# Graph attention and a mixture of experts: copies of a head issued later, weight splits and loads reordered, experts in four blocks of ten slots

**Trace summary.** The page is one execution under the profiler, slowest core; times in us unless marked ns, Lnnn a source line. Parts: engine busy times, 40 slices in busy tenths (PEclk is TensorE's granted clock), DMA queues, the critical chain, the costliest instruction groups (busy, mean ns, idle before and its releaser), DMA issues.

```text
span 1185.3 us, 31626 instructions
## 1 busy us (share of the span) xinstructions
PE 1065.9 (90%) x13144; PEld 811.7 (68%) x13144; DVE 854.9 (72%) x1491; ACT 702.4 (59%) x766; POOL 139.9 (12%) x179
## 2 busy tenths in 40 slices
PE   5795999999899999896857699999999999998997
PEld 4443899999899999873445466666566666665775
DVE  5555999989999899966878666666665656665464
ACT  3425998798988889844722155555555555554100
POOL 4000000000000000011100112121211212120640
PEclk9997999999999999998979799999999999998999
DMA  9903112141121122137662546666666766658651
GB/s 247 107 2 121 38 38 74 38 109 38 38 73 38 38 74 73 38 47 242 142 176 80 169 151 197 222 204 214 212 212 197 228 196 204 217 170 269 205 188 44
DMA packets 97862, 159.19 MB, mean 134 GB/s; under 512 B 38720, under 2 KB 38720, under 8 KB 95680
## 3 DMA queue, kind: packets, MB, share of 16 engines
q1 hardware_dynamic: 89520, 133.88, 34.8%
q0 software_dynamic: 8224, 23.60, 10.1%
HBM read 140.55 MB, written 21.10 MB: 136 GB/s over the span
## 4 chain that ended last, share of the span: by engine, by line
PE 44%; ACT 21%; issue 12%; DVE 11%; DMA 3%; POOL 0%; DVEq 0%; ACTq 0%; POOLq 0%
PE p_gate_up L1370 17%; ACT over L660 16%; PE p_expert_gate_up L1370 9%; PE p_down L1394 8%; PE p_expert_down L1370 5%; DVE own L762 2%; PE p_y L956 2%; DMA x_parts<-rows 2%; DVE g L693 1%; DVE pick L778 1%; PE p_x_turned L1404 1%; DVE pick L783 1%; DVE sums L740 1%; DVE even L747 1%; ACT sums L629 1%
## 5 line engine op out<-in xcount | busy, mean ns | idle before, releaser
L660 ACT ACTIVATE over<-a_row,neg_b 128x2048 int8<-128x2048 f32 x168 | 324.1, 1993 | 0.0
L1370 PE MATMUL p_gate_up<-x_parts,w_shared_parts 128*128 128x256 f16 (+1 forms) x2112 | 252.6, 278 | 14.7 <-DVE w_shared_parts L1066 10.3
L1370 PEld LDWEIGHTS p_gate_up<-x_parts,w_shared_parts 128*128 128x128 f16 x2112 | 209.2, 100 | 55.5 <-DVE w_shared_parts L1066 10.4
L855 PE MATMUL acc_later<-g,pick 128*128 128x132 f16 x2560 | 235.6, 221 | 1.8 <-DVE pick L778 1.8
L858 PE MATMUL acc_later<-g,mask 128*128 128x66 f16 x2560 | 235.1, 197 | 0.0
L855 PEld LDWEIGHTS acc_later<-g,pick 128*128 128x128 fp8e4 x2560 | 233.1, 99 | 2.0 <-DVE pick L778 2.0
L858 PEld LDWEIGHTS acc_later<-g,mask 128*128 128x128 fp8e4 x2560 | 232.9, 98 | 0.0
L855 PE MATMUL acc_first<-g,pick 128*128 128x132 f16 x1536 | 150.5, 223 | 36.0 <-DVE pick L778 28.1
L855 PEld LDWEIGHTS acc_first<-g,pick 128*128 128x128 fp8e4 x1536 | 141.3, 100 | 42.2 <-DVE pick L778 19.2
L858 PE MATMUL acc_first<-g,mask 128*128 128x66 f16 x1536 | 149.1, 198 | 0.0
L1529 ACT ACTIVATE silu<-p_gate_up 128x256 f32<-128x256 f32 x88 | 33.7, 383 | 184.2 <-PE p_gate_up L1370 184.2
(11 more groups left out here) (205 smaller groups left out, 1351.2 us busy)
## 6 DMA issues: line engine op xcount, KB each, us to landing
w_raw<-in_w_gate_up SPq DMA_DIRECT2D x43, 1024.0 KB, 5.9
w_raw<-in_w_down SPq DMA_DIRECT2D x42, 512.0 KB, 4.6
a_row<-a_rows SPq DMA_DIRECT2D x16, 1024.0 KB, 4.7
y_rows<-y_out SPq DMA_DIRECT2D x40, 256.0 KB, 5.1
w_raw<-in_w_shared SPq DMA_DIRECT2D x11, 768.0 KB, 5.8
x<-in_x SPq DMA_DIRECT2D x8, 1024.0 KB, 7.3
mask<-in_adj_t POOLq DMA_DIRECT2D x16, 256.0 KB, 20.2
xn_rows<-rows SPq DMA_DIRECT2D x16, 256.0 KB, 2.4
```

Source lines behind the costliest of these rows:

```text
L660: act.activation(over[o % OVER][:], a_row[h % 2][:], ACT.Sign, scale=-1.0, bias=keep["neg_b"][:, h * T + j:h * T + j + 1]).then_inc(over_r ...
L855: of_pick = pe.matmul(out, pick[j % RING][:, t * P:(t + 1) * P].bitcast(F8), operands[:, j, 0:2 * GW], start=(j == 0 and r == 0), stop=Fal ...
L1370: mm = pe.matmul(out_ap, lhs(a, c), rhs(b, c), start=(n == 0), stop=(n == 3 * count - 1))
```

**Timings so far.**

- median of 3 runs: 1186.91 us (1186.59 to 1189.12)
- the profiled execution's own time: 1187.13 us
- its span: 1185.3 us
- busy in the span: PE 1065.9 (90%), DVE 854.9 (72%), ACT 702.4 (59%), POOL 139.9 (12%)
- mean granted clock of the tensor engine: 0.965

**Computes.**

```python
# x: (2048, 512), adj: (2048, 2048) of 0 and 1; 16 heads of 32
def gnn(x, adj, W_seq, a1, a2, W_out, b_out):
    seq = (x @ W_seq).reshape(N, H, DH)
    scores = score1[:, :, None] + score2[:, None, :]      # seq . a1, seq . a2
    scores = leaky_relu(scores, 0.2) + (1.0 - adj) * -65500.0
    hidden = einsum('hij,jhd->ihd', softmax(scores), seq).reshape(N, D)
    return elu(hidden @ W_out + b_out)

def ffn(x, ...):                                          # 16 experts, top 2, FF 256; shared FF 1408
    shared = silu(x @ shared_w_gate.T) * (x @ shared_w_up.T) @ shared_w_down.T
    shared = shared * sigmoid(x @ shared_gate_w.T)
    rw, sel = top_k(softmax(x @ gate_w.T), 2);  rw = rw / rw.sum(-1)
    g, h = split(einsum('nd,edf->nef', x, w_gate_up), 2)
    return einsum('nef,efd,ne->nd', silu(g) * h, w_down, combine) + shared

x = x + gnn(layernorm(x), adj, ...)
x = x + ffn(layernorm(x), ...)
```

**Change tried.** In the heads, `HARD` has a period of four heads instead of two (ACT makes 172 sign patterns instead of 168, DVE 84 instead of 88), the last row tile of `acc_later` is copied and folded with the others instead of by instructions of its own, and `high_even` of head h - 2 is issued after the second sign of head h instead of at the end of head h - 1. In the projection there are four row buffers instead of two, the loads of x and of the shared weights are issued between the first rows' transpositions, and the splits of the first shared weights come after earlier tiles. In the last layer the experts run in blocks 2 to 5, ten slots in each, placed evenly over the 22 steps; the choice is cut into pieces that are spread over block 0 and block 1.

```diff
-HARD = [[2, 5, 7, 10, 12, 14], [2, 5, 8, 11, 14]]
+HARD = [[2, 5, 7, 10, 12, 14], [2, 5, 8, 11, 14], [2, 5, 8, 11, 14], [2, 5, 8, 11, 14]]
-COPY_LATER_AT, COPY_FIRST_AT, HIGH_AT = 2, 4, 6
-OPERAND_AT, LOW_EVEN_AT, FOLD_LATER_AT, FOLD_FIRST_AT, COUNTS_AT, LOW_AT = 1, 2, 4, 7, 8, 11
+HIGH_EVEN_AT, COPY_LATER_AT, COPY_FIRST_AT, HIGH_AT = 1, 2, 4, 6
+OPERAND_AT, FOLD_LATER_AT, LOW_EVEN_AT, FOLD_FIRST_AT, COUNTS_AT, LOW_AT = 1, 4, 5, 7, 8, 11
-SPLIT_AFTER = [7, 9, 11, 13]
+SPLIT_AFTER = [3, 5, 7, 9]
+LOW_SPLIT_AFTER = [7, 10]
+ROWS = 4
-PER_BLOCK = 8
-FEW = SLOTS - PER_BLOCK
-SLOT_BLOCKS = SLOTS // PER_BLOCK
+PER_BLOCK = 10
+FIRST_BLOCK = 2
+EXTRA_BLOCK = 6
+FEW = PER_BLOCK * (EXTRA_BLOCK - FIRST_BLOCK)
-CHOOSE_AT, RANKS_AT, EXPS_AT, COUNT_AT = 1, 1, 2, 3
-SHARES_AT = 9
-MARK_FROM = 6
+BEST_AT, RANKS_AT, EXPS_AT, COUNT_AT = 2, 6, 6, 8
+SHARES_AT = 10
+MARK_FROM = 2
...
@@ attention_heads, copy_later (fold_later alike)
-            act.activation(sums_later, half_of(later_banks, 1), ACT.Copy).then_inc(later_copied, 1)
-            act.activation(sums_last, last_half(1), ACT.Copy).then_inc(later_copied, 1)
+            act.activation(sums_later, half_of(acc_later, 1), ACT.Copy).then_inc(later_copied, 1)
@@ attention_heads, sync
-        load_x(2)
-        sp.wait_ge(heads_in[H // PER_GROUP - 1], 16)
-        sp.wait_ge(heads_in[H // PER_GROUP], 16)
-        load_x(3)
@@ attention_heads, scalar
+                if n == HIGH_EVEN_AT and h > 1:
+                    high_even(h - 2, all_tiles, h - 1)
                 if n == COPY_LATER_AT and h > 0:
                     copy_later(h - 1)
...
-            if h > 0:
-                high_even(h - 1, all_tiles, h)
+        high_even(H - 2, all_tiles, H - 1)
@@ output_projection, sync
         sp.wait_ge(projected, 1)
-        for f in range(4):
-            sp.dma_start(keep["s_raw"][f], io["w_shared"][f].rearrange("p a d -> p (a d)"))\
-              .then_inc(keep["w_in"][f], 16)
+        load_shared(0)
         for t in range(T):
-            q = t % 2
+            q = t % ROWS
             sp.wait_ge(row_low, t + 1)
             sp.dma_start_transpose(
                 out=x_parts[:, :, :, t * P:(t + 1) * P].rearrange("p r c m -> p (r c) m"),
-                in_=flat(rows[q][:])).then_inc(rows_in[q], 16)
-            sp.dma_start(dram["xn_rows"][t * P:(t + 1) * P, :], flat(rows[q][:])).then_inc(rows_saved[q], 16)
+                in_=flat(rows[q][:])).then_inc(rows_done[q], 16)
+            sp.dma_start(dram["xn_rows"][t * P:(t + 1) * P, :], flat(rows[q][:])).then_inc(rows_done[q], 16)
+            if t == 0:
+                load_x(2)
+            if t == 2:
+                load_x(3)
+            if t in (1, 3, 5):
+                load_shared((t + 1) // 2)
 
     def route(pe, t):
-        pe.wait_ge(rows_in[t % 2], 16 * (t // 2 + 1))
+        pe.wait_ge(rows_done[t % ROWS], 32 * (t // ROWS + 1))
@@ output_projection, vector, in the loop over t
-        for f in range(2):
-            dve.wait_ge(keep["w_high_ready"], f + 1)
-            ...
+            if t in LOW_SPLIT_AFTER:
+                low_shared(LOW_SPLIT_AFTER.index(t))
@@ feed_forward
     def places(i):
-        for g in range(3 * PER_BLOCK):
-            yield g // 3, g % 3, (steps[g] if g < len(steps) else None)
+        count = 3 * PER_BLOCK
+        for g in range(count):
+            before, after = g * len(steps) // count, (g + 1) * len(steps) // count
+            yield g // 3, g % 3, (steps[before] if after > before else None)
@@ feed_forward, vector, body
-                    if zero and f == CHOOSE_AT:
-                        choose()
+                    if zero and f == BEST_AT:
+                        first_logits()
+                    if zero and f in (BEST_AT, BEST_AT + 2):
+                        best((f - BEST_AT) // 2)
+                    if zero and f in (BEST_AT + 1, BEST_AT + 3):
+                        lowest((f - BEST_AT) // 2)
...
-                    if zero and f in (COUNT_AT + 2, COUNT_AT + 3):
-                        rows(f - COUNT_AT - 2)
-                    if zero and MARK_FROM <= f < MARK_TO:
+                    if one and f < 2:
+                        rows(f)
+                    if one and MARK_FROM <= f < MARK_TO:
                         mark(f)
```

More of the change, by code:

```diff
@@ L554, in soft_before @@
     def soft_before(h):
-        return sum(len(SOFT[k % 2]) for k in range(h))
+        return sum(len(SOFT[k % 4]) for k in range(h))
     def hard_before(h):
-        return sum(len(HARD[k % 2]) for k in range(h))
+        return sum(len(HARD[k % 4]) for k in range(h))
     def half_of(banks, s):
@@ L568, in attention_heads @@
     sums_first = by_bank(sums[:, 0:FIRST, :])
[L569 to L574, removed]
+    sums_later = by_bank(sums[:, FIRST:FIRST + PER_BANK * LATER_BANKS, :])
     def staged_part(h, tiles, r):
@@ L654, in scalar @@
             act.wait_ge(rows_in[h % 2], (h // 2 + 1) * 16)
-            for n, j in enumerate(SOFT[h % 2]):
+            for n, j in enumerate(SOFT[h % 4]):
                 o = soft_before(h) + n
@@ L699, in fold_later @@
         def fold_later(h):
-            dve.wait_ge(later_copied, (h + 1) * 2)
-            dve.tensor_tensor(sums_later, sums_later, half_of(later_banks, 0), ALU.add).then_inc(later_read, 1)
-            dve.tensor_tensor(sums_last, sums_last, last_half(0), ALU.add).then_inc(later_read, 1)
+            dve.wait_ge(later_copied, h + 1)
+            dve.tensor_tensor(sums_later, sums_later, half_of(acc_later, 0), ALU.add).then_inc(later_read, 1)
         def fold_first(h):
@@ L763, in compare @@
                               float(TRUE), ALU.is_gt, ALU.mult).then_inc(compared, 1)
+        dve.memset(acc_later[:, LATER_BANKS - 1, 2 * GW:PER_BANK * 2 * GW], 0.0).then_inc(folded, 1)
         operand(0)
@@ L770, in vector @@
             n, m = soft_before(h), hard_before(h)
-            steps = 5 * (h - 1)
+            steps = 5 * (h - 1) + 1
             for j in range(T):
-                if j + 1 in HARD[q]:
+                if j + 1 in HARD[h % 4]:
                     compare(h, j + 1, m)
                 wait_from(dve, pick_used, h * T + j - RING + 1)
-                if j in SOFT[q]:
+                if j in SOFT[h % 4]:
                     dve.wait_ge(over_ready, n + 1)
@@ L802, in vector @@
                         dve.wait_ge(first_read, h)
-                        dve.wait_ge(later_read, 2 * h)
+                        dve.wait_ge(later_read, h)
                         weigh_counts(h - 1, all_tiles, steps)
@@ L816, in vector @@
         low_even(H - 2, all_tiles, H - 1)
-        steps = 5 * (H - 1)
+        steps = 5 * (H - 1) + 1
         for part, tiles in enumerate((firsts, laters)):
@@ L823, in vector @@
                 fold_later(H - 1)
-                dve.wait_ge(later_read, 2 * H)
+                dve.wait_ge(later_read, H)
             weigh_counts(H - 1, tiles, steps)
@@ L835, in picked @@
         def picked(h, j):
-            if j in SOFT[h % 2]:
-                pe.wait_ge(over_used, soft_before(h) + SOFT[h % 2].index(j) + 1)
+            if j in SOFT[h % 4]:
+                pe.wait_ge(over_used, soft_before(h) + SOFT[h % 4].index(j) + 1)
             else:
-                pe.wait_ge(hard_used, hard_before(h) + HARD[h % 2].index(j) + 1)
+                pe.wait_ge(hard_used, hard_before(h) + HARD[h % 4].index(j) + 1)
         def place(h, t):
@@ L885, in tensor @@
                 weigh(h, j, firsts)
-            wait_from(pe, later_read, h * 2)
+            wait_from(pe, later_read, h)
             for j in range(LEAD):
@@ L907, in output_projection @@
     normal = [sb(f"normal{q}", [P, D], F32) for q in range(2)]
-    rows = [sb(f"rows{q}", [P, 2, D], F16) for q in range(2)]
+    rows = [sb(f"rows{q}", [P, 2, D], F16) for q in range(ROWS)]
     stats, mv, var, power, rstd = keep["row_stats"]
@@ L919, in output_projection @@
     normed, row_high, row_low = sem("normed2"), sem("row_high"), sem("row_low")
-    rows_saved, rows_in = keep["rows_saved"], [sem(f"rows_turned{q}") for q in range(2)]
+    rows_done = keep["rows_done"]
     routed, logits_ready = sem("routed"), keep["logits_ready"]
@@ L926, in sync, with load_x, load_shared @@
     def sync(sp):
-        sp.wait_ge(projected, 1)
-        for f in range(4):
+        xv = io["x"].rearrange("(t p) d -> p t d", p=P)
+        def load_x(part):
+            tiles = slice(part * (T // 4), (part + 1) * (T // 4))
+            sp.dma_start(x1[:, tiles, :], xv[:, tiles, :]).then_inc(x_in[part], 16)
+        def load_shared(f):
             sp.dma_start(keep["s_raw"][f], io["w_shared"][f].rearrange("p a d -> p (a d)"))\
               .then_inc(keep["w_in"][f], 16)
+        sp.wait_ge(projected, 1)
+        load_shared(0)
         for t in range(T):
-            q = t % 2
+            q = t % ROWS
             sp.wait_ge(row_low, t + 1)
@@ L984, in high_row @@
         def high_row(t):
-            q = t % 2
+            q = t % ROWS
```

(94 more changed lines are left out.)

**Outcome.** The kernel now needs 3.8% less time.

| | before | after |
|---|---|---|
| median | 1187.26 us (4 runs, 1186.59 to 1189.12) | 1143.14 us (4 runs, 1140.59 to 1146.57) |
| ratio | | 0.9621, 95% interval 0.9604 to 0.9637 |
| span of the profiled execution | 1185.3 us | 1144.8 us |
| its mean granted clock | 0.965 | 0.977 |

The kernel is 44 us faster; 57 us were forecast, and the time lies in the range, 4 us from its slow end. The profiled execution of after is the slowest of its four (1146.57 us).

The account below looks back on a forecast made before the run. Nearly full tensor engine, DVE and ACT were taken to bound the heads, DVE's work block 0, matmuls the eight-expert blocks. Heads 21 + projection 12 + first blocks 27 - ten slots 3 = 57 us, so 1130 us, between 1113 and 1147.

Parts of the forecast that it names:

- The heads: Heads: ACT's stop for DVE's join should go, 23.9 us a head against 25.34, over 15 heads 21 us.
- coupling losses: Heads: the engines need 23.0 to 23.7 us a head; 23.9 was taken after these losses.
- The projection: Output projection: splits moved forward, four row buffers and spaced loads give back 12 us of 22.7 us of waits.
- The first blocks: Last layer's first two blocks: block 0 about 48 us instead of 70, 22 us, plus 5 from the clock.
- The 5 us for the clock: Block 0 with the projection's last wait: a clock that no longer falls (0.84 there) gives 5 us more.
- Ten slots in a block: Last layer's expert blocks: ten slots in 22 steps leave eight places without shared work, charged 3 us.
- The way to the other side: Slots stall 2 us each, heads gain nothing, projection held 20 us more: 1195 us; slower had chance 0.02.

**Why the prediction held, and which of its terms were mis-sized.**

**The heads: 21 us forecast, 24 measured. This is the main cause.** More than half of the 44 us comes from one copy on ScalarE. In the kernel before, ScalarE copied a head's joined result at the end of the next head, and stood still until VectorE had joined it: 46.2 us in 17 waits. The change issues this copy two sign operations into the head after. The wait fell to 7.4 us, VectorE's waits for ScalarE's sign patterns from 30.2 to 9.8, and the heads from 25.3 to 23.5 us each. With only the changed heads the kernel took 1164.75 us (ratio 0.9796, 24 us); with the whole change but this copy put back, it took 1166.52 us (ratio 0.9822 against 0.9621), again 24 us. The new share of signs between ScalarE and VectorE, which the second kernel kept, showed no gain of its own; whether the moved copy needs it was not run. The prediction named the stop and said 21 us by 23.9 us a head; it left 0.4 us a head too much for coupling losses. It also multiplied by 15 heads, which at the measured 1.8 us a head would be 27 us, so the two errors cancel in part, and that is luck. Four heads now take 94.15 us with TensorE busy for 93.5, VectorE for 92.3 and ScalarE for 92.1: three engines at 98 to 99%, so that a better order could save at most 0.6 us in four heads.

**The projection: 12 us forecast, about 7 measured. This is the first step that was too large.** The prediction took about half of two waits, 10.3 us for two splits of weights at the end of VectorE's queue and 12.4 us of the router's matmuls for turned rows. The first went. The second did not: in the projection it is still 12.7 us, and 4.7 us more of it stand in block 0, 17.4 in all. With separate semaphores for the store and the transposition it was still 15.2 us, and the kernel only 4 us faster; so it is the transposed rows that come late. And the 10.3 us had been hiding something. With the changed projection and the last layer as before, the projection was 10.8 us shorter, and block 0 4.9 us longer: it reached the last rows before they were turned and waited 3.8 us for them. The router's last matmuls, on which the choice of experts depends, then started 11.46 us into the block instead of 8.21. Most of the rest of the 4.9 us came later in the block, where two steps behind stops took 4.61 and 5.29 us instead of 3.65 and 4.92.

The clock was no part of this loss at the head of the block. The step of 24 matmuls behind the wait took 4.23 us instead of the usual 2.78, but in the kernel before, the first step behind the stop of 10.28 us took 5.15. The granted clock of the block's first 10 us was 0.76 before and 0.85 here (567.56 to 577.56 us). Both are mixtures of the two levels of 1.2 and 2.4 GHz, after the engine had stood still. The Trainium skill, in "TensorE: Matmul & The Clock Gate", section "What's actually happening", says that the clock falls to its lower level after idleness and returns with activity; by that rule, the trace agrees: both slow steps stand right behind a stop.

**The first blocks: 27 us forecast, about 20 measured.** That VectorE's work of the choice set block 0's length was right: TensorE had 55.1 us of matmuls in 74.7 us. Spread over two blocks, the choice costs 56.15 + 46.27 us where a block of shared steps alone needs about 43 (11 pairs of a gate-and-up and a down step, 3.92 us from one pair's start to the next). So block 0 and the choice cost 59 us, against 79.63 in the kernel with the changed heads and projection and the last layer as before. The prediction wanted 48 us for block 0; it took 56. What it left out are the waits for the last rows, this time 0.88 and 3.83 us, with a second step of 5.07 us behind them, and 2.53 us at the end of the block for VectorE. The timeline of TensorE in block 0 of the changed kernel:

```profile
569.84 2.78 PE L1379 MATMUL p_gate_up<-x_parts,w_shared_parts 128*128 128x256 f16 x24
573.50 0.46 PE L952 MATMUL p_l<-wr,x_parts 128*128 128x17 f16 x12 [0.88 <-DMA xn_rows<-rows]
577.79 0.49 PE L952 MATMUL p_l<-wr,x_parts 128*128 128x17 f16 x12 [3.83 <-DMA xn_rows<-rows]
578.14 5.07 PE L1379 MATMUL p_gate_up<-x_parts,w_shared_parts 128*128 128x256 f16 x24
...
624.68 1.47 PE L1403 MATMUL p_down<-w_shared_parts,a_parts 128*128 128x512 f16 x6 [2.53 <-DVE a_parts L1680]
```

The 5 us for the clock were of the right size: the kernel before had three slow steps in block 0, each behind a stop (5.15, 3.65 and 4.92 us where 2.78 is usual, 5.4 us too much in all), and the changed kernel has one, 2.3 us too much; the very first expert product, 5.30 us before, takes 2.76. But the start of the term was misread. The prediction took a stretch of 80.34 us from 596.50 us on and took the stop of 10.3 us off it, to 70. The stop began at 591.83, and only 5.6 us of it lie in the stretch: block 0 alone took 74.73 us. From there to the 48 us it expected is already 27, the clock included, so that the sum came to the same by luck.

The terms for the projection and the blocks were taken from waits and windows of the trace before, and neither asked what would end last once the waits were gone.

**Ten slots in a block: 3 us charged, 8 lost.** Four ten-slot blocks and a shared one take 4 x 92.39 + 43.1 = 412.7 us; five eight-slot blocks took 5 x 80.9 = 404.5. The prediction had the right mechanism in general words, places without a shared step that would have hidden an expert's copies, and guessed the price. The cause is more precise. In the second third of a slot, ScalarE's program had half of a weight split (1.05 us) ahead of the copy that the down product waits for. Where no shared step stands between the two halves of the split, both run before the copy (1.99 us), and TensorE waits 0.89 us even behind a shared down product; this is so eight times. Where no shared step stands between the transposition and the down product, it waits 1.24 us, four times. Together these are 12.1 us, against 4.4 before. The Trainium skill, "Perfetto Trace Analysis", section "Tensor Engine Instruction (MATMUL, LD_WEIGHTS)", says that ScalarE and VectorE take their instructions in strict order; by that rule the copy can't pass the split, and the trace agrees (in the kernel with the shared steps moved, the copy runs at 841.41, behind 1.99 us of splits from 839.52). Two runs settle it. With the shared steps moved so that one stands behind every transposition, the wait was 14.2 us and the kernel took 1145.34 us, no better. With the copy issued ahead of the split it was 2.1 us, a block took 89.73 us, and the kernel 1133.55 us, 10 us less.

**The sum.** 21 + 12 + 27 - 3 = 57 was forecast; 24 + 7 + 14 = 45 is what the three parts gave when they were added one after the other, and 44 is the difference of the medians. What is missing is the projection's (5 us) and the last layer's (10 us: 24 forecast, 14 measured); the heads gave 3 us more than forecast and hide part of it. The time came out 4 us inside the range.

**The way to the other side** was that 40 slots would stall for 2 us each, that the added signs would set the heads' pace, and that the projection would be held up by another 20 us. Nothing of it came: the heads gained 24 us, the projection 7, and the slots waited 0.3 us each. Its sum was also wrong: 80 us of stalls and 20 of the projection, less 27 of the blocks, lead from 1187 to 1260 us, not to the 1195 that it gave.

**What to carry to other kernels.**

An engine that waits at the end of a loop body for another engine's result, and whose next work does not need that result, should do that work first: moving one 0.6 us copy behind two independent operations gave 24 us over the heads. In an engine with several kinds of work in one queue, the copy that TensorE waits for goes ahead of splits that are needed only a slot later; here the exchange of two lines gave 10 us. When a wait is taken off, measure the stretch that is left from the end of the wait, and look for what the wait was hiding, above all data that arrive by DMA at their own pace, before its full length is put into the sum.

**What the runs showed that was not expected.**

TensorE, VectorE and ScalarE, tied together by rings of buffers, all ran at 98 to 99% for four heads (92.1 to 93.5 of 94.15 us); coupling losses of 0.4 us a head more had been reckoned with. And a wait of 3.8 us for one row tile cost more than itself: the step behind it took 5.07 us instead of 2.78, with a granted clock of 0.80 over 570 to 580 us. The kernel before paid this too, behind other stops (5.15, 3.65 and 4.92 us).
